# Layer 2 of a four-layer graph network: where ScalarE spreads the same-segment factor

**Profiler page.** The page is one execution under the profiler, slowest core; times in us unless marked ns, Lnnn a source line. Parts: engine busy times, 40 slices in busy tenths (PEclk is TensorE's granted clock), DMA queues, the critical chain, the costliest instruction groups (busy, mean ns, idle before and its releaser), DMA issues. The chain is left out here.

```text
span 4954.9 us, 41861 instructions
## 1 busy us (share of the span) xinstructions
PE 1536.9 (31%) x10560; PEld 1164.4 (24%) x10560; DVE 2966.5 (60%) x7494; ACT 766.2 (15%) x1449; POOL 3276.4 (66%) x3172
## 2 busy tenths in 40 slices
PE   7735413555655530000005455145555000000000
PEld 2112103554545530000005444033444000000000
DVE  8857746888888869993463242266555688860000
ACT  1001112332333310000001111033333000000000
POOL 0067776777777763887736777776563777747777
PEclk9867756787887765555555555565555555555555
DMA  6121141111111121011100000111111122210000
GB/s 241 66 73 27 27 141 40 39 43 39 43 41 39 43 82 63 11 12 13 13 6 23 23 25 23 31 46 45 45 44 32 51 60 56 56 41 13 13 13 12
DMA packets 151641, 216.98 MB, mean 44 GB/s; under 512 B 56970, under 2 KB 129554, under 8 KB 149394
## 3 DMA queue, kind: packets, MB, share of 16 engines
q1 hardware_dynamic: 46770, 147.28, 8.6%
q0 software_dynamic: 100672, 54.93, 7.3%
q10 hardware_dynamic: 4032, 12.85, 0.7%
HBM read 119.83 MB, written 111.05 MB: 47 GB/s over the span
## 5 line engine op out<-in xcount | busy, mean ns | idle before, releaser
L384 POOL DMA_INDIRECT XS<-x_table,idx_i x784 | 883.7, 1127 | 355.4 <-issue 236.0
L384 POOL DMA_INDIRECT got<-x_table,dst_i x392 | 385.0, 982 | 379.6 <-DMA x_table<-XS 248.2
L387 POOL DMA_INDIRECT x_table<-put,row_i x392 | 407.3, 1039 | 221.9 <-issue 123.3
L384 POOL DMA_INDIRECT XS<-x2s_table,kept x392 | 404.1, 1031 | 219.1 <-issue 116.0
L387 POOL DMA_INDIRECT out_dram<-XS,kept x392 | 379.6, 968 | 168.8 <-issue 127.2
L384 POOL DMA_INDIRECT got<-aug_table,src_i x392 | 396.6, 1012 | 134.8 <-issue 119.2
L387 POOL DMA_INDIRECT pay_table<-put,XS x392 | 404.8, 1033 | 119.5 <-issue 119.5
L790 PE MATMUL carry_ps<-ident,ends 128*32 128x128 f32 x8 | 3.0, 372 | 1437.2 <-PEq L344 1437.2
L863 PE MATMUL J_ps<-hot_lo,hot_hi 128*128 128x392 f16 x1584 | 362.3, 367 | 247.8 <-DVE hot_lo L1282 247.8
L790 PEld LDWEIGHTS carry_ps<-ident,ends 128*32 128x32 f32 x8 | 0.8, 101 | 1438.1 <-issue 1438.1
L895 PE MATMUL J_ps<-XS 128*128 128x196 f16 x1584 | 185.0, 281 | 435.8 <-PEq L344 435.4
(11 more groups left out here) (375 smaller groups left out, 4946.6 us busy)
## 6 DMA issues: line engine op xcount, KB each, us to landing
XS<-key_rows SPq DMA_DIRECT2D x99, 256.0 KB
x_table<-XS SPq DMA_DIRECT2D x1, 14112.0 KB, 34.9
aug_table<-XS SPq DMA_DIRECT2D x1, 14112.0 KB, 38.2
HD<-in_x_dram SPq DMA_DIRECT2D x2, 6272.0 KB, 21.9
x_table<-in_x_dram SPq DMA_DIRECT2D x1, 12544.0 KB, 53.5
XS<-x_table,idx_i POOLq DMA_INDIRECT x784, 2.4
XS<-x_table SPq DMA_DIRECT2D x28, 448.0 KB, 3.4
out_dram<-XS ACTq DMA_DIRECT2D x28, 448.0 KB, 2.6
```

What stands on the lines that cost most here:

```text
L384: return pool.indirect_dma_start(dest, None, table, bass.IndirectOffsetOnAxis(ap=rows, axis=0))
L387: return pool.indirect_dma_start(table, bass.IndirectOffsetOnAxis(ap=rows, axis=0), data, None)
```

**Starting point.**

| what | value |
|---|---|
| device time, median of 3 (lowest, highest) | 4953.48 us (4947.84, 4955.8) |
| profiled execution: its own time, its span | 4956.63 us, 4954.9 us |
| PE busy, whole span | 1536.9 us (31%) |
| DVE busy | 2966.5 us (60%) |
| ACT busy | 766.2 us (15%) |
| POOL busy | 3276.4 us (66%) |
| from 3160 to 3845 us (layer 2): DVE, POOL, ACT, PE busy of 685.0 us | 411.44, 407.13, 237.36, 338.65 us |
| granted TensorE clock in that stretch | 0.59 of full speed |

**Task.**

```python
h = jnp.maximum(_layernorm(x), 0.0)
e = jnp.concatenate([h[src], h[dst], edge_attr_16], axis=-1)   # 32 + 32 + 16
u = leaky_relu(e @ W1 + b1)                                   # 56 wide
v = leaky_relu(u @ W2 + b2)                                   # 32 wide
agg = segment_max(v, dst)                                     # 0 for a node without edges
x = x + jnp.maximum(agg, h)
```

**Patch.** ACT's loop body becomes a function. The spread of `facx` leaves the head of a chunk's list; chunk 0 has its own ahead of the loop, and each chunk, right after its copy into `cat` and before its spread of `facm`, spreads `facx` of the next chunk into the other buffer. The last two chunks stand behind the loop, the last of them without a spread of `facx`. DVE, PE, POOL and SP are as before.

```diff
-            with act.Fori(0, TURNS) as i:
-                for b in range(2):
-                    c = i * 2 + b
-                    spread(facx[b], b, sameD, c)
-                    take(act, attr_loaded[b], 16)
...
-                    nc.scalar.activation(cat[:, :, F:2 * F], hd[b][:, :, :], ACT.Copy).then_inc(cat_ready, 1)
-                    spread(facm[b], b, digitD, c)
...
+            def l2_edges(b, c, more=True):
+                take(act, attr_loaded[b], 16)
+                nc.scalar.activation(cat[:, :, 2 * F:2 * F + A], attr_c[b][:, :, :], ACT.Copy).then_inc(attr_used[b], 1)
+                root(2 * C)
+                take(act, hd_ready)
+                nc.scalar.activation(cat[:, :, F:2 * F], hd[b][:, :, :], ACT.Copy).then_inc(cat_ready, 1)
+                if more:
+                    spread(facx[1 - b], 1 - b, sameD, c + 1)
+                spread(facm[b], b, digitD, c)
+                copy_cat(0)
+                copy_cat(1)
...
+            spread(facx[0], 0, sameD, 0)
+            with act.Fori(0, TURNS - 1) as i:
+                for b in range(2):
+                    l2_edges(b, i * 2 + b)
+            l2_edges(0, CHUNKS - 2)
+            l2_edges(1, CHUNKS - 1, more=False)
```

More of the change, by code:

```diff
@@ L747, in copy_hid @@
                                      ACT.Copy, scale=0.01).then_inc(hid_copied, 1)
-            with act.Fori(0, TURNS) as i:
-                for b in range(2):
-                    c = i * 2 + b
-                    spread(facx[b], b, sameD, c)
-                    take(act, attr_loaded[b], 16)
-                    nc.scalar.activation(cat[:, :, 2 * F:2 * F + A], attr_c[b][:, :, :], ACT.Copy).then_inc(attr_used[b], 1)
-                    root(2 * C)
-                    take(act, hd_ready)
-                    nc.scalar.activation(cat[:, :, F:2 * F], hd[b][:, :, :], ACT.Copy).then_inc(cat_ready, 1)
-                    spread(facm[b], b, digitD, c)
[L759 to L768, removed]
+            def l2_edges(b, c, more=True):
[9 more added lines that the diff above has]
+                copy_cat(1)
+                for g in range(4):
+                    copy_hid(g)
+                    if g < 2:
+                        copy_cat(g + 2)
+                    if g == 1:
+                        act.sem_inc(cat_used, 1)
+                act.sem_inc(turned, -4)
+                act.sem_inc(hid_ready, -4)
+            spread(facx[0], 0, sameD, 0)
+            with act.Fori(0, TURNS - 1) as i:
+                for b in range(2):
+                    l2_edges(b, i * 2 + b)
+            l2_edges(0, CHUNKS - 2)
+            l2_edges(1, CHUNKS - 1, more=False)
             ov = out[0:NP, :].rearrange("(p r) f -> p r f", p=P)
```

**Outcome.** New time over old: 0.9762, so faster.

The changed kernel takes 4842.19 us (median of 4 runs, 4839.16 to 4845.28), the kernel before 4954.64 us (median of 4). The ratio is 0.9762, 95% interval 0.9742 to 0.9781: 2.4% faster, about 112 us. The forecast was 4835 us in a range of 4820 to 4872 us.

What follows compares the result with a forecast made beforehand. The prediction took a serial ring to bound layer 2 before the change and POOL, at 18.6 us a chunk, after it. A gain of 128 us at most, less about 10 us, gave 118 us and 4835 us, range 4820 to 4872.

Steps and rivals of the forecast that it cites:

- The ring bounds layer 2, and POOL only waits in it: Layer 2: one serial ring, 23.9 us a chunk; DVE idles 161.4 us ahead of its scan, POOL is held 103.1 us.
- After the change POOL bounds: Layer 2 after the change: POOL's round of 18.6 us a chunk is the next limit, above DVE's own 18.1 us.
- 18.1 us: DVE's own layer-2 round a chunk after the change: 23.9 us less 5.8 us of idle time ahead of the scan.
- ACT stalls 1.9 us at the early spread: ACT's early spread waits about 1.9 us for the scan at line 1786 to release the buffer; copies come 1-2 us later.
- ACT's copies would just be done when the square root is wanted: ACT's layer-2 copies, overlapping the next chunk's scan and layernorm, should just be done when the square root is wanted.
- POOL needs 519.7 us for its 392 gathers: POOL in layer 2: from 3165.9 to 3788.7, less 103.1 us of waits, it needs 519.7 us, 18.6 us a chunk.
- 128 us at most, less about 10 us for rounds of DVE or ACT that exceed POOL's: Layer 2's end: last chunk's use of gathered rows moves from about 3817 to near 3689; about 10 us back leaves 118 us.
- The way to a slower kernel, all gathers stretched to 1.69 us: DVE's denser work stretches gathers from 0.94 to 1.69 us; POOL's round becomes 29 us, kernel about 5090 us; slower chance 0.02.

**Why the prediction was right.**

The kernel became 112 us faster because DVE's first scan of each layer-2 chunk no longer waits for ACT to finish the copies of the chunk before. The scan needs a broadcast factor from ACT, and ACT works through its list in order: the factor stood behind twelve copies that follow PE's transposes and multiplications. DVE, ACT and PE thus took turns around one ring of 23.4 us a chunk, and DVE idled 161.4 us ahead of the scan in 28 chunks; with the factor made one chunk ahead it idles 4.9 us. Two runs show that it is the place in the list that counts. With the early spread moved behind ten of the twelve copies, still one chunk ahead and into the other buffer, DVE waits 108.8 us again and the kernel takes 4900.5 us, between 4954 and 4842. And leaving 2 of 14 gathers out of each chunk from the third on does nothing to the kernel before (4953.2 us), so POOL's gathers were not what held it. Nor is it TensorE's clock, whose granted share in layer 2 rose from 0.59 to 0.63 of full speed: with one release of the semaphore fewer it was 0.53 from 3160 to 3700 us, and the kernel took 4840.3 us.

Point by point:

- *The ring bounds layer 2, and POOL only waits in it.* Right. The two waits, 161.4 us of DVE and 103.1 us of POOL, both went, to 4.9 us and to nothing.
- *After the change POOL bounds.* Right. POOL waits for nothing but its own issue gaps, and with 2 of 14 gathers left out of each chunk from the third on the changed kernel takes 4804.6 us, 38 us less, where DVE's own round of 17.8 us is the next limit. The forecast had 18.1 us for it, since it spread the first chunk's 12.4 us wait for its gathers over the rounds.
- *ACT stalls 1.9 us at the early spread.* Wrong, without effect on the time. I took it that the spread had to wait for the segment-maximum scan of the chunk before. Layer 1's loop ends with one release of the semaphore over for each buffer, and layer 2 adds another, so two are in stock, one for each of the two factors, and the spread waits for a scan long past. The trace shows it starting with no wait. With one release taken out, ACT did stall 2.2 us at each spread, and the kernel took 4840.3 us, the same: ACT's idle time ahead of the square root, 150.2 us, fell to 72.8 us and was not used up. I had thought ACT's copies would just be done when the square root is wanted; after the first chunk they are done 4.7 us ahead of it ((150.2 - 22.3) / 27).
- *POOL needs 519.7 us for its 392 gathers.* This is the term that was mis-sized. I had subtracted its 103.1 us of waits from the time it took before. It took 3700.0 - 3163.2 = 536.8 us with no such wait, 17.1 us more. Page lines of the kernel before and of the changed one show where (busy, mean ns of one, idle before, issue):

```profile
L384 POOL DMA_INDIRECT XS<-x2s_table,kept x392 | 404.1, 1031 | 219.1 <-issue 116.0
```

```profile
L384 POOL DMA_INDIRECT XS<-x2s_table,kept x392 | 412.8, 1053 | 124.3 <-issue 124.3
```

  The gathers themselves took 8.7 us more, and issue gaps 8.3 us more: 20 of them, some 0.3 us each, had lain inside the waits that I subtracted, 6 us in all. The rest lies in three longer gaps, one at every 112th gather, which sum to 5.7 us after and 3.5 us before; the runs don't show what they are.
- *128 us at most, less about 10 us for rounds of DVE or ACT that exceed POOL's.* The size was near, 112.8 us in layer 2, but not for that reason: POOL never waited for DVE or ACT. It was POOL's longer round that gave back the 15 us. That the forecast came so near is in part luck: an allowance of 10 us for one cause stood in for 15 us of another.
- *The way to a slower kernel, all gathers stretched to 1.69 us.* It came about in small: the mean went from 1.031 to 1.053 us, which is the 8.7 us above, and not to 1.69 us.

**What to carry to other kernels.**

When an engine waits for a small result of another that works in order, look at what stands ahead of that result in the other's list, not at its own price: here a 0.58 us spread held up 5.8 us a chunk. Ahead of moving it, count the releases in stock on the semaphore that it takes, back to the stage before; and take the gain only as far as the next engine's round, measured without the waits and with its issue gaps put back. After the move the bottleneck is elsewhere (here POOL's gathers, then DVE 1.4 us a chunk below), so more slack on ACT is worth nothing: the run in which ACT stalled 2.2 us a chunk took the same time.

**What the runs showed of the hardware.**

A gather's time on POOL varies with what DVE does beside it, which I had not counted. The mean of a layer-2 gather was 1031 ns at a round of 23.4 us, 1039 ns at 21.5 us, 1053 ns at 19.2 us and 1068 ns at 17.8 us, while the shortest stayed at 938 to 941 ns. (In the kernel before with 12 gathers a chunk it was 1038 ns at 23.5 us.)

To overlap a DVE instruction is not what makes a gather long: in the changed kernel 206 of the 256 gathers of at most 0.97 us overlap one too. What sets the long ones apart is what DVE does as the gather starts. All 87 layer-2 gathers of more than 1.2 us started during a DVE instruction that reads two tensors from SBUF and that ran on for at least 0.4 us, and each ended 0.70 to 0.84 us after that instruction did. The kernel before has 50 such gathers, all 50 of the same kind. The 34 gathers of the changed kernel whose first 0.4 us lay wholly beside a reduction or a segment-maximum scan (one tensor from SBUF; the scan's other is in PSUM) took at most 0.95 us. Eight that started at most 0.04 us after an instruction with two such tensors had begun took 0.94 or 0.95 us, and there that instruction took 0.03 to 0.06 us longer than elsewhere. First one beside a reduction, then two of the long ones:

```profile
3454.52 1.09 DVE L1034 TENSOR_REDUCE var<-sqr 128x28 f32<-128x896 f32 x1
3454.62 0.94 POOL L384 DMA_INDIRECT XS<-x2s_table,kept  x1 [0.30 <-issue]
```

```profile
3483.13 0.93 DVE L1765 TENSOR_TENSOR XS<-XS,hist 128x448 f32<-128x448 f32 x1 [0.90 <-DVEq L344]
...
3483.36 1.40 POOL L384 DMA_INDIRECT XS<-x2s_table,kept  x1 [0.30 <-issue]
...
3484.57 1.16 DVE L1770 TENSOR_TENSOR_SCAN XS<-XS 128x480 f32<-128x480 f32 x1 [0.17 <-DVEq L344]
...
3485.07 1.42 POOL L384 DMA_INDIRECT XS<-x2s_table,kept  x1 [0.30 <-issue]
```

The Trainium skill, GPSIMD Engine Reference, section Specifications, says that POOL shares its SBUF interfaces with DVE and contends with DVE instructions that have two inputs in SBUF, among others. These traces agree with it, at 1.40 us beside such an instruction against 0.94 us beside one with a single input there; no run here took those DVE instructions away, so the cause of the stretch is read from the order of starts and ends, and not shown by a change.
